# A gated scan whose step operands are laid in PSUM, with the r gate split into two products

**Profile.** How to read it: one execution, slowest core, us unless ns; L and a number is a source line. 1 busy time by engine, 2 the same in 40 slices (tenths; PEclk the granted TensorE clock), 3 DMA queues, 4 the chain that set the end, 5 groups by cost and what they waited for, 6 DMA issues and landing times. The chain is left out here.

```text
span 1435.2 us, 25714 instructions
## 1 busy us (share of the span) xinstructions
PE 1131.7 (79%) x7716; PEld 797.6 (56%) x7716; DVE 969.0 (68%) x2887; ACT 530.7 (37%) x1234; POOL 584.2 (41%) x913
## 2 busy tenths in 40 slices
PE   8999999999999986999746662257866876885783
PEld 5656565666665643989635552245644644564562
DVE  4676867767676862153558875718877877886877
ACT  3444444444444440131214443942232232222221
POOL 2433334333343330010126665606644644662763
PEclk9999999999999995565667775565555556556555
DMA  4020101102010002100010000672342523344221
GB/s 131 1 64 1 63 16 47 48 15 63 0 63 0 20 0 64 25 1 0 0 70 30 29 0 2 187 260 61 82 96 76 139 58 116 86 90 137 56 57 45
DMA packets 53063, 82.59 MB, mean 58 GB/s; under 512 B 14902, under 2 KB 27590, under 8 KB 52454
## 3 DMA queue, kind: packets, MB, share of 16 engines
q1 hardware_dynamic: 50374, 80.43, 19.9%
q10 hardware_dynamic: 2592, 0.97, 0.3%
HBM read 58.24 MB, written 8.81 MB: 47 GB/s over the span
## 5 line engine op out<-in xcount | busy, mean ns | idle before, releaser
L294 POOL TENSOR_TENSOR zh<-z,h 128x512 f32<-128x512 f32 x64 | 94.9, 1483 | 245.2 <-ACT z L237 245.2
L375 DVE SCALAR_TENSOR_TENSOR n_pre<-ps,b_hh,r 128x512 f32<-128x512 f32 x80 | 59.6, 745 | 84.0 <-ACT r L235 83.3
L1410 ACT ACTIVATE ps<-ps,bias 128x64 f32<-128x64 f32 x128 | 37.2, 291 | 212.6 <-PE ps L1611 212.6
L1611 PE MATMUL ps<-x_par,wh 128*32 128x64 f32 x2048 | 82.8, 311 | 33.5 <-DVE x_par L1502 30.2
L385 DVE TENSOR_TENSOR n<-n,z 128x512 f32<-128x512 f32 x80 | 70.4, 879 | 43.9 <-ACT n L247 43.1
L235 ACT ACTIVATE r<-ps,b_rz 128x512 f32<-128x512 f32 x80 | 55.0, 687 | 118.5 <-PE ps L504 118.5
L1611 PE MATMUL ps<-xr,wh 128*32 128x64 f32 x1024 | 56.2, 313 | 51.3 <-DVE xr L1544 51.3
L1467 POOL TENSOR_TENSOR sums<-sums,far 128x256 f32<-128x256 f32 (+7 forms) x116 | 89.0, 767 | 10.1 <-DVE sums L1561 10.1
L1611 PEld LDWEIGHTS ps<-x_par,wh 128*32 128x32 f32 x2048 | 52.4, 157 | 66.4 <-DVE x_par L1502 55.3
L1448 POOL TENSOR_TENSOR near_x<-x_par,coefs 128x64 f32<-128x64 f32 x124 | 42.7, 344 | 113.7 <-DVE x_par L1534 71.5
L1599 PE MATMUL ps<-x_fm,wx 128*128 x256 | 77.5, 449 | 13.0 <-issue 8.1
(11 more groups left out here) (216 smaller groups left out, 2894.5 us busy)
## 6 DMA issues: line engine op xcount, KB each, us to landing
coefs<-near_coefs SPq DMA_DIRECT2D x16, 320.0 KB, 6.9
coefs<-near_coefs SPq DMA_DIRECT2D x16, 288.0 KB, 7.1
h_in<-in_x_fm SPq DMA_DIRECT2D x16, 256.0 KB
x_rows<-in_x_nm SPq DMA_DIRECT2D x16, 256.0 KB
adj<-in_adj_nm SPq DMA_DIRECT2D x16, 256.0 KB, 9.1
X<-in_x_nm SPq DMA_DIRECT2D x8, 512.0 KB, 4.7
x_in<-X SPq DMA_DIRECT2D x16, 256.0 KB, 2.3
staged<-X SPq DMA_DIRECT2D x8, 512.0 KB, 3.0
```

What stands on the lines that cost most here:

```text
L294: nc.gpsimd.tensor_tensor(zh[:, s, :], z[:, s, :], src[:, s, :], ALU.mult).then_inc(zh_ready, 1)
L375: nc.vector.scalar_tensor_tensor(out=n_pre[:, s, :], in0=ps[:, HN[s], :], scalar=b_hh[:, 2:3], in1=r[:, s, :], op0=ALU.add, op1=ALU.mult). ...
L1611: one = nc.tensor.matmul(ps[rows, bank, column], wh[:, which, rows], moving, start=False, stop=True, skip_group_check=True)
```

**Timings so far.**

- median of 3 executions: 1440.78 us (1437.84 to 1444.35)
- the profiled execution: 1437.19 us, span 1435.2 us
- TensorE busy: 1131.7 us (79%)
- VectorE busy: 969.0 us (68%)
- ScalarE busy: 530.7 us (37%)
- GpSimd busy: 584.2 us (41%)

**Reference program.**

```python
def step(h, i):
    x = jnp.take(h_e, i, axis=1)
    row = jnp.take(norm_adjT, i, axis=1)
    x_par = jnp.einsum('bj,bjd->bd', row, h)
    iou = x @ W_ioux.T + b_ioux + x_par @ W_iouh.T + b_iouh
    r, z = jnp.split(iou, 2, axis=1)
    r, z = (jax.nn.sigmoid(r), jax.nn.sigmoid(z))
    hc = jnp.tanh(x @ W_coux.T + b_coux + x_par * r @ W_couh.T + b_couh)
    h_new = z * x_par + (1.0 - z) * hc
    h = jax.lax.dynamic_update_slice(h, h_new[:, None, :], (0, i, 0))
    return (h, None)
h_out, _ = jax.lax.scan(step, h_e, jnp.arange(n))
```

**Patch.** The sigmoids are written back into the PSUM columns that they are read from. `near_z`, the product z times `near_x` and the product z times `x_par` go to a PSUM bank (`OWN`), while `hc` and `late` move to SBUF. The product z times `x_par` moves from GpSimd to VectorE, where one instruction of 128 columns forms it together with z times `near_x`. On VectorE the sum that gives `x_par` comes ahead of `fresh`, and `early` ahead of `near_z`. TensorE forms the r gate of every step but the first of a span from `early` and then from `late`, which are two products added in PSUM; the z gate still takes `x_par`, and it now also waits for `fresh`.

```diff
--- before.py
+++ after.py
@@ -1239,29 +1239,36 @@
         mv = sb("mv4", [P, BLOCKS, NG, 2])
         rstd = sb("rstd4", [P, BLOCKS, NG])
         spare = sb("spare4", [P, 1])
-        z = sb("z3", [P, 2, B])
-        x_par = sb("x_par", [P, 2, B])
+        hc = sb("hc3", [P, 2, B])
+        x_near = sb("x_near", [P, 2, 2, B])
         xr = sb("xr", [P, B])
-        near_x = sb("near_x", [P, B])
-        near_z = sb("near_z", [P, B])
         fresh = sb("fresh", [P, B])
-        z_near_x = sb("z_near_x", [P, B])
         early = sb("early", [P, B])
-        zx = sb("zx", [P, 2, B])
+        late = sb("late", [P, B])
         far = sb("far", [P, 2, REACH - 1, B])
         adj_span = sb("adj_span", [P, B, SPAN])
         base_rows = sb("base_rows", [P, 2, 512])
         ps = ctx.enter_context(nc.psum_tensor("ps4", [P, 8, 512], F32))
-        R, Z, C, CORR, TURN, SHORT = (0, 1), (2, 3), 4, 5, 6, 7
+        R, Z, C, CORR, TURN, OWN = (0, 1), (2, 3), 4, 5, 6, 7
         TILED = (C, CORR)
-        BASE = (TURN, SHORT)
+        BASE = (TURN, OWN)
         FOUR = P // SPAN
         identity = consts["identity"]
 
-        def short(at):
-            return ps[:, SHORT, at * B:(at + 1) * B]
-
-        r, hc, late = short(0), (short(1), short(2)), short(3)
+        def own(at, rows=1):
+
+            return ps[:, OWN, at * B:(at + rows) * B]
+
+        z_products = own(0, 2).rearrange("p (k b) -> p k b", k=2)
+        z_near_x, zx, near_z = own(0), own(1), own(2)
+
+        def x_par(n):
+            return x_near[:, n % 2, 1]
+
+        def gate_column(banks, n):
+
+            p, s = divmod(n, S)
+            return ps[:, banks[p % 2], s * B:(s + 1) * B]
 
         w_in, small_in = sem("w3_in"), sem("small3_in")
         between_in, between_ready = sem("between_in"), sem("between_ready")
@@ -1274,11 +1281,11 @@
         r_done, z_done, c_done = sem("r3_done"), sem("z3_done"), sem("c3_done")
         r_ready, z_ready, hc_ready = sem("r3_ready"), sem("z3_ready"), sem("hc_ready")
         x_ready, xr_ready = sem("x_par_ready"), sem("xr_ready")
-        near_x_ready, near_z_ready, z_near_x_ready = sem("near_x_ready"), sem("near_z_ready"), sem("z_near_x_ready")
+        near_x_ready, near_z_ready, zx_ready = sem("near_x_ready"), sem("near_z_ready"), sem("zx_ready")
         corr_added, early_ready, late_ready = sem("corr_added"), sem("early_ready"), sem("late_ready")
         fresh_ready = sem("fresh_ready")
         far_ready, near_added, far_added = sem("far_ready"), sem("near_added"), sem("far_added")
-        zx_ready, h_ready = sem("zx_ready"), sem("h3_ready")
+        h_ready = sem("h3_ready")
         h_turned, h_nm_ready, rows_in = sem("h_turned"), sem("h_nm_ready"), sem("rows_in")
         inverse_in, kept_in, stored = sem("inverse_fm_in"), sem("kept_in"), sem("stored")
         added, stats_ready, moments_ready = sem("added4"), sem("stats4_ready"), sem("moments4_ready")
@@ -1405,14 +1412,14 @@
                 for n in range(SPAN):
                     p, s = divmod(n, S)
                     turn = span * SPAN + n + 1
-                    at = slice(s * B, (s + 1) * B)
                     act.wait_ge(r_done, turn)
-                    nc.scalar.activation(r, ps[:, R[p % 2], at], ACT.Sigmoid, bias=bias[:, 0:1]).then_inc(r_ready, 1)
+                    nc.scalar.activation(gate_column(R, n), gate_column(R, n), ACT.Sigmoid,
+                                         bias=bias[:, 0:1]).then_inc(r_ready, 1)
                     act.wait_ge(z_done, turn)
-                    nc.scalar.activation(z[:, n % 2], ps[:, Z[p % 2], at], ACT.Sigmoid,
+                    nc.scalar.activation(gate_column(Z, n), gate_column(Z, n), ACT.Sigmoid,
                                          bias=bias[:, 1:2]).then_inc(z_ready, 1)
                     act.wait_ge(c_done, turn)
-                    nc.scalar.activation(hc[n % 2], ps[:, C, n % 2 * B:(n % 2 + 1) * B], ACT.Tanh,
+                    nc.scalar.activation(hc[:, n % 2], ps[:, C, n % 2 * B:(n % 2 + 1) * B], ACT.Tanh,
                                          bias=bias[:, 2:3]).then_inc(hc_ready, 1)
                     if s == 0 and p:
                         lay_rows(span * BLOCKS + p - 1, p - 1)
@@ -1445,7 +1452,8 @@
                             pool.wait_ge(coefs_in[p % 2], (span * (BLOCKS // 2) + p // 2 + 1) * 16 * S)
                         alone(pool, consts["identity_in"])
                         pool.wait_ge(x_ready, turn)
-                        nc.gpsimd.tensor_tensor(near_x[:], x_par[:, n % 2], coef(n, 0, 1).squeeze(1), ALU.mult).then_inc(near_x_ready, 1)
+                        nc.gpsimd.tensor_tensor(x_near[:, n % 2, 0], x_par(n), coef(n, 0, 1).squeeze(1),
+                                                ALU.mult).then_inc(near_x_ready, 1)
                     if n and FARS[n - 1] > 0:
 
                         if n > 1:
@@ -1454,10 +1462,6 @@
                         alone(pool, consts["identity_in"])
                         pool.wait_ge(far_ready, span * FAR_NODES + n)
                         nc.gpsimd.tensor_tensor(sums[:, n + 1], sums[:, n + 1], far[:, (n - 1) % 2, 0], ALU.add).then_inc(near_added, 1)
-                    alone(pool, consts["identity_in"])
-                    pool.wait_ge(z_ready, turn)
-                    pool.wait_ge(x_ready, turn)
-                    nc.gpsimd.tensor_tensor(zx[:, n % 2], z[:, n % 2], x_par[:, n % 2], ALU.mult).then_inc(zx_ready, 1)
                     if n and FARS[n - 1] > 1:
 
                         rows, count = slice(n + 2, n + 1 + FARS[n - 1]), FARS[n - 1]
@@ -1493,18 +1497,16 @@
                 dve.wait_ge(hc_ready, turn)
                 if n + 1 < SPAN:
                     dve.wait_ge(near_z_ready, step)
-                    nc.vector.tensor_tensor(late, near_z[:], hc[n % 2], ALU.mult).then_inc(late_ready, 1)
-                nc.vector.scalar_tensor_tensor(out=fresh[:], in0=z[:, n % 2], scalar=1.0, in1=hc[n % 2],
+                    nc.vector.tensor_tensor(late[:], near_z, hc[:, n % 2], ALU.mult).then_inc(late_ready, 1)
+                    dve.wait_ge(late_ready, step)
+                    nc.vector.tensor_tensor(x_par(n + 1), early[:], late[:], ALU.add).then_inc(x_ready, 1)
+                nc.vector.scalar_tensor_tensor(out=fresh[:], in0=gate_column(Z, n), scalar=1.0, in1=hc[:, n % 2],
                                                op0=ALU.subtract, op1=ALU.mult, reverse0=True).then_inc(fresh_ready, 1)
-                if n + 1 < SPAN:
-                    dve.wait_ge(early_ready, step)
-                    dve.wait_ge(late_ready, step)
-                    nc.vector.tensor_tensor(x_par[:, (n + 1) % 2], early[:], late, ALU.add).then_inc(x_ready, 1)
-                dve.wait_ge(zx_ready, turn)
                 if s == 0:
                     dve.wait_ge(h_turned, span * BLOCKS + p + 1)
+                dve.wait_ge(zx_ready, turn)
                 dve.wait_ge(fresh_ready, turn)
-                nc.vector.tensor_tensor(h_new[:, p % 2, s], fresh[:], zx[:, n % 2], ALU.add).then_inc(h_ready, 1)
+                nc.vector.tensor_tensor(h_new[:, p % 2, s], fresh[:], zx, ALU.add).then_inc(h_ready, 1)
                 if FARS[n] > 0:
                     if n > 1:
 
@@ -1531,7 +1533,7 @@
                 nc.vector.tensor_tensor(sums[:, :, graphs], ps[:, BASE[1], :].rearrange("p (b i) -> p i b", i=SPAN),
                                         inverse_fm[:, :, graphs], ALU.mult).then_inc(sums_ready, 1)
                 dve.wait_ge(sums_ready, span + 1)
-                nc.vector.tensor_copy(x_par[:, 0], sums[:, 0]).then_inc(x_ready, 1)
+                nc.vector.tensor_copy(x_par(0), sums[:, 0]).then_inc(x_ready, 1)
                 for n in range(SPAN):
                     p, s = divmod(n, S)
                     turn, step = span * SPAN + n + 1, span * NEAR + n + 1
@@ -1541,14 +1543,13 @@
                         after_tanh(span, n - 1)
                     dve.wait_ge(r_ready, turn)
                     dve.wait_ge(x_ready, turn)
-                    nc.vector.tensor_tensor(xr[:], x_par[:, n % 2], r, ALU.mult).then_inc(xr_ready, 1)
+                    nc.vector.tensor_tensor(xr[:], x_par(n), gate_column(R, n), ALU.mult).then_inc(xr_ready, 1)
+                    dve.wait_ge(z_ready, turn)
                     if n + 1 < SPAN:
-                        near = coef(n, 0, 1).squeeze(1)
-                        dve.wait_ge(z_ready, turn)
-                        nc.vector.scalar_tensor_tensor(out=near_z[:], in0=z[:, n % 2], scalar=1.0, in1=near,
-                                                       op0=ALU.subtract, op1=ALU.mult, reverse0=True).then_inc(near_z_ready, 1)
                         dve.wait_ge(near_x_ready, step)
-                        nc.vector.tensor_tensor(z_near_x[:], z[:, n % 2], near_x[:], ALU.mult).then_inc(z_near_x_ready, 1)
+                        nc.vector.tensor_tensor(z_products, x_near[:, n % 2],
```

(33 more changed lines are left out.)

**Forecast.** The prediction took the scan's chain of 128 serial steps, with VectorE and GpSimd waiting for each other, as the limit. Its terms, -30 + 17 + 5 = -8 us, gave 1432.8 us, forecast as 1432 us, range 1406 to 1456 us.

**After the run.** The edit cost 0.97% of the run time.

The changed kernel takes 1452.64 us (median of 8 executions, 1444.74 to 1460.37) against 1438.25 us before (8 executions beside it). The ratio is 1.0097, with a 95% interval of 1.0068 to 1.0127: about 1% slower, where 1432 us had been forecast. The profiled execution took 1450.01 us, against 1437.19 before. Of these 12.8 us, 2.1 lie ahead of the scan, where nothing was changed: its first `x_par` starts at 969.0 us instead of 966.9.

What follows compares the result with a forecast made beforehand.

Steps and rivals of the forecast that it cites:

- About 30 us of waiting lie on the path: Scan, VectorE's `early` sums waiting for GpSimd: with one operand in PSUM, about 30 us would come off.
- 5 us on the later `far` and TensorE's extra products: Scan: cost of `far` starting some 0.3 us later on VectorE and of TensorE's second r product, 5 us together.
- I expect little of that: Scan, r gate starting from `late`, not `x_par` (0.32 us later): little gain, as VectorE reaches `xr` no earlier.
- about 17 us, on the path: Scan, `x_par` sum with two SBUF operands: waits for GpSimd's `step_mat` builds, half of their 34.7 us, about 17 us.
- The slower rival named in the prediction: Scan: `x_par` also waits for wide additions, VectorE's later work slips some 0.3 us a step, about 1455 us; slower: chance 0.30.

**Why the prediction was wrong.**

The forecast was 1432 us; measured were 1452.64 us, 1.0% slower than before. The main cause is the second product of the r gate on TensorE: with the product of the early part alone left out the kernel took 1441.67 us, and with the r gate as one product again 1441.78 us, each about 11 us less (12 to 13 us by the ratios to the kernel before that ran beside each). Another 5.9 us go to the late part's place in SBUF, where the split reads it: with one r product and the late part in PSUM the kernel took 1435.92 us. A node is called odd or even by its number in its span, counted from 0; "filler" is TensorE's work for later nodes, put into the gaps of a step.

- "About 30 us of waiting lie on the path, and with one operand in PSUM `early` should lose them", said the prediction of the waits behind GpSimd. They were lost, but not all of them lay on the path. The `early` sums fell from 57.7 to 27.4 us, yet from the end of the tanh to `late` the 124 steps took 19.0 us, after 29.5 before, so only 10.5 us came off there. Part of the rest is a dearer tanh: its result now goes to SBUF (a move that was not undone by itself), and `late` follows its end by 0.09 to 0.10 us at the quickest steps where 0.03 us had been enough, which over 124 steps is some 8 us by estimate; the tanh itself took 0.313 us instead of 0.288, 3.1 us in all. And where the wait was long, TensorE was late as well: at node 9 of a span, a step with much filler, `late` had waited 0.79 us before and waits 0.09 now, but TensorE is free of its filler no sooner than 1.13 us after the end of the tanh, and even with one r product `xr` gained only 0.26 us there, from 2.22 to 1.96 us after the tanh. The wait had hidden a TensorE queue. (The prediction let the `early` sum of its example end with GpSimd's addition at 1103.21 us; by its row it ends 0.08 us later.)
- "5 us on the later `far` and TensorE's extra products" was the price set for the work that the change adds. This is the step that turned the sign: the second r product by itself cost 11 to 13 us. At node 9 of the second span the early part was ready at 1115.61 us, but its product began at 1117.05, right behind the filler that TensorE had taken up first. At such steps the early product starts when the late one could have. In the second to fourth spans, where TensorE's granted clock was 0.50 throughout these steps, the stretch from `late` to the next `xr` is 0.20 to 0.22 us longer than with one r product at 10 of the 15 odd nodes that have a successor, which is the product's own 0.21 us; at the other five it is 0 to 0.10 us longer. Over all four spans the odd nodes took 103.1 us from `late` to the next `xr` before, 118.6 with the change and 110.8 with one r product.
- Of the earlier start of the r gate the prediction had said "I expect little of that". That held. In the same three spans the r sigmoid came 0.1 to 0.5 us sooner than with one r product at nine of the 16 even nodes, but `xr` gained only at nodes 12, 28 and 30, by 0.05, 0.11 and 0.26 us; elsewhere VectorE came to it no sooner, as at node 4, where it is behind `far`. At the even nodes 6, 14, 20 and 22 the early product stood behind filler too, and `xr` lost 0.16 to 0.21 us.
- The sum for `x_par`, which now has two SBUF operands, was to wait for GpSimd, with "about 17 us, on the path". The wait was sized rightly, 15.4 us (42.8 against 27.4 us), but not what it is worth: 5.9 us with one r product, and less in the changed kernel, since at many of those steps TensorE is later still. There GpSimd's `step_mat` builds cut to a sixteenth of their columns took the sums to 32.1 us, and the steps at half clock gained some 0.6 us a span. The slower rival named in the prediction, `x_par` holding everything behind it, gave a time close to the measured one, 1455 us, by a mechanism that carries only the smaller part of it. That the range, up to 1456 us, takes in the result is therefore luck.

In the forecast the gain was too large and the TensorE term too small; that VectorE and GpSimd wait for each other was right. The Trainium skill ("SBUF — State Buffer", section "SBUF: two separate sides") says that a VectorE instruction with two SBUF inputs and a GpSimd instruction that reads SBUF lock each other out for a whole instruction. The traces agree: the 68 `early` sums that took over 0.3 us before, and the 49 such sums for `x_par` after, all end 0.08 us after a GpSimd instruction, and either sum takes 0.22 us once one operand is in PSUM.

**What to carry to other kernels.**

Before splitting a product so that one part can start early, see whether its engine is idle at that time. Here TensorE was still in its filler at the odd nodes, the early part started when the late part could have, and at 10 of 15 its full price of 0.21 us lay on the path. Look before at what comes last at the consumer (here `far` ahead of `xr` on VectorE), for a sooner start behind another limit is worth nothing: at node 4 an r sigmoid 0.14 us sooner left `xr` where it was. And a wait that is taken away is worth the distance to the next limit, not its length: at node 9 a wait that fell from 0.79 to 0.09 us was worth 0.26.

**What had not been expected of the hardware.**

- ScalarE's tanh into SBUF took 0.31 us and its reader began 0.09 to 0.10 us after its end at the quickest steps; into PSUM it took 0.29 us and 0.03 us. The z sigmoid shows the same of the duration, 0.314 us into SBUF before and 0.289 us into PSUM after. The Trainium skill ("ScalarE: Activation LUTs", section "Step-by-step: what each stage is for") says that ScalarE reaches PSUM faster than SBUF, and the traces agree. The tanh was not moved back by itself.
- TensorE's granted clock was 0.50 in nearly all of the scan (1.2 GHz), but in the first span of the changed kernel it stood at 1.00 (2.4 GHz) through four steps with much filler, from the tanh of node 20 to that of node 24. The windows below set them against the same four steps of the second span.

```profile
1033.20:1044.10 10.90, 8.13 (x157) 6.01 (x158) 8.69 (x37) 3.53 (x12) 6.64 (x16) 1.00 0.01 2
...
1151.70:1165.60 13.90, 12.09 (x157) 9.55 (x158) 8.82 (x38) 3.23 (x12) 6.58 (x16) 0.50 0.01 2
```

The columns are the window, its length, busy time and instructions of TensorE, its weight loads, VectorE, ScalarE and GpSimd, the granted clock, the DMA share and GB/s. The steps took 10.9 us at the full clock and 13.9 at half, which agrees with TensorE setting their length. Just ahead, TensorE had been busy for 3.25 of 3.70 us in the first span, where the clock rose, and for 3.45 of 3.90 us in the second, where it did not. How often this comes may be part of why the changed kernel's times lie as far apart as 1444.74 and 1460.37 us: the fastest execution has the highest mean clock, 0.745, and the slowest the lowest, 0.732. But the six between them don't fall in order (1456.73 us at 0.741, 1452.27 at 0.734), so it stays open.
